# Graph layer with residual norm: part of the dense addition of a constant moves from VectorE to TensorE and ScalarE

**Profiler page.** How to read it: one execution, slowest core, us unless ns; L and a number is a source line. 1 busy time by engine, 2 the same in 40 slices (tenths; PEclk the granted TensorE clock), 3 DMA queues, 4 the chain that set the end, 5 groups by cost and what they waited for, 6 DMA issues and landing times.

```text
span 1274.6 us, 16668 instructions
## 1 busy us (share of the span) xinstructions
PE 755.4 (59%) x3665; PEld 511.0 (40%) x3665; DVE 1049.4 (82%) x3727; ACT 869.1 (68%) x2192; POOL 956.4 (75%) x995
## 2 busy tenths in 40 slices
PE   3775000021122222232219999999999999999991
PEld 1442000010011111121106776776667767766670
DVE  6999999999999999999976666666676666666673
ACT  3797887778778777788875555556555555665553
POOL 7777777777777777777767777777777777777775
PEclk9898555555566666666659999999999999999996
DMA  8577999999999999999862333333444334434321
GB/s 296 175 274 252 369 416 372 389 397 334 381 371 351 394 349 355 354 342 346 324 247 87 105 109 111 116 115 114 119 119 118 119 117 121 120 118 120 115 93 68
DMA packets 87516, 292.93 MB, mean 230 GB/s; under 512 B 29265, under 2 KB 43962, under 8 KB 62584
## 3 DMA queue, kind: packets, MB, share of 16 engines
q1 hardware_dynamic: 32072, 116.46, 26.3%
q10 hardware_dynamic: 14368, 102.81, 19.5%
q0 software_dynamic: 40976, 72.60, 18.7%
HBM read 168.19 MB, written 128.72 MB: 233 GB/s over the span
## 4 chain that ended last, share of the span: by engine, by line
DVE 48%; PE 41%; DMA 4%; POOL 3%; ACT 2%; issue 2%; SPq 0%; ACTq 0%; POOLq 0%; DVEq 0%
PE ps L911 22%; DVE bst L724 19%; DVE xy L690 16%; PE ps L883 7%; PE ps L872 7%; DVE mv L699 4%; DMA out_dram<-xd,six 3%; PE ps L896 3%; DVE oh_lo L668 3%; POOL out_dram L420 2%; PE ps L905 2%; ACT xy L471 1%; DVE oh_hi L666 1%; DVE rstd L733 1%; PE ps L863 1%
## 5 line engine op out<-in xcount | busy, mean ns | idle before, releaser
L409 POOL DMA_INDIRECT look<-degree_root_table,tix x394 | 373.0, 947 | 120.2 <-issue 120.2
L471 ACT ACTIVATE xy<-xy,nmr,rstd 128x256 f32<-128x256 f32 (+1 forms) x783 | 404.3, 587 | 72.4 <-DVE nmr L713 68.9
L911 PE MATMUL ps<-w_sb,ab 128*128 128x256 f32 x1584 | 386.0, 399 | 0.0
L872 PE MATMUL ps<-xs,match 128*1 128x256 f32 x394 | 123.8, 397 | 436.8 <-ACT xs L528 278.6
L911 PEld LDWEIGHTS ps<-w_sb,ab 128*128 128x128 f32 x1584 | 305.5, 198 | 65.3 <-issue 24.6
L724 DVE BATCH_NORM_STATS2 bst<-xy 128x6 f32<-128x256 f32 (+1 forms) x783 | 266.1, 401 | 0.0
L420 POOL DMA_INDIRECT out_dram<-xd,six x197 | 198.3, 1007 | 64.9 <-issue 53.6
L390 POOL DMA_INDIRECT xs<-in_x_dram,rix x197 | 194.6, 988 | 60.8 <-issue 57.3
L690 DVE TENSOR_TENSOR xy<-xy,ps 128x2048 f32<-128x2048 f32 x98 | 222.9, 2274 | 0.0
L401 POOL DMA_INDIRECT xd<-in_x_dram,rix x182 | 174.2, 957 | 55.5 <-issue 55.5
L872 PEld LDWEIGHTS ps<-xs,match 128*1 128x1 f32 x394 | 17.3, 80 | 488.9 <-issue 488.4
(11 more groups left out here) (81 smaller groups left out, 926.2 us busy)
## 6 DMA issues: line engine op xcount, KB each, us to landing
xy<-in_x_dram SPq DMA_DIRECT2D x97, 1024.0 KB, 8.8
out_dram<-xy ACTq DMA_DIRECT2D x97, 1024.0 KB, 8.4
kr<-edge_keys SPq DMA_DIRECT2D x99, 128.0 KB, 3.2
look<-degree_root_table,tix POOLq DMA_INDIRECT x394, 6.0
xs<-in_x_dram,rix POOLq DMA_INDIRECT x197, 2.9
out_dram<-xd,six POOLq DMA_INDIRECT x197, 2.4
xd<-in_x_dram,rix POOLq DMA_INDIRECT x182, 2.9
xy<-in_x_dram SPq DMA_DIRECT2D x1, 672.0 KB, 8.8
```

Of the source, the lines that this page charges most:

```text
L409: nc.gpsimd.indirect_dma_start(look[:, t, k:k + 1], None, table, bass.IndirectOffsetOnAxis(ap=tix[:, t, k:k + 1], axis=0)).then_inc(s_look ...
L471: ins = nc.scalar.activation(xy[0:pc, slot, r, :], xy[0:pc, slot, r, :], ACT.Identity, scale=rstd[0:pc, slot, r:r + 1], bias=nmr[0:pc, slo ...
L872: nc.tensor.matmul(ps_c, match[:, t // 2 % NM, t % 2, 0:1], xs[:, t % KX, :], start=True, stop=True).then_inc(s_csum, 1)
L911: last = nc.tensor.matmul(acc, ab[:, q % NA, m, h, k, :], w_sb[:, m, k, :], start=False, stop=(h == 1 and m == 1 and k == KB - 1))
```

**Old kernel.**

- median of 3 runs: 1277.41 us
- profiled execution: 1276.38 us, span 1274.6 us
- busy: VectorE, GpSimd, ScalarE, TensorE: 1049.4, 956.4, 869.1, 755.4 us
- dense stage: from the start to about 660 us
- VectorE busy, 410 to 480 us and 480 to 550 us: 70.00 of 70 us in both
- ScalarE busy there: 56.70 and 54.09 us
- TensorE busy there: 18.41 and 20.78 us
- granted clock of TensorE there: 0.60 in both
- DMA share there: 0.97 in both, 368 and 350 GB/s
- L690, the addition of the constant: x98, mean 2274 ns, 222.9 us
- additions of two plain chunks in turn: start at 235.88 and 241.35 us
- steps around a pair: additions start at 538.49, 548.34 and 553.81 us

**Computes.**

```python
def gnn(feat, W1, W2, b, src, dst):
    out_deg = jnp.maximum(segment_sum(ones, src, n), 1.0)
    in_cnt = segment_sum(ones, dst, n)
    t1 = feat @ W1
    msg = t1[src] + feat[src] * feat[dst] @ W2
    msg = msg / (jnp.sqrt(out_deg[src]) * jnp.sqrt(out_deg[dst]))[:, None]
    agg = segment_sum(msg, dst, n)
    embed = jnp.where(in_cnt[:, None] > 0, t1 + agg, 0) + b
    embed = leaky_relu(embed, negative_slope=0.01)
    return embed / jnp.maximum(norm(embed, axis=1), 1e-12)

out = layernorm(x + gnn(x, W1, W2, b, src, dst))
```

**Change tried.** In chunks 11 to 96 VectorE adds the constant to 6 of the 8 rows. For the last two rows TensorE sums the constant (three bf16 parts times ones) and the rows (times the identity) in a PSUM bank, and ScalarE copies the bank back over the rows at the start of its dense step; VectorE waits for that copy ahead of measuring the last three rows. The bank is one of the two that held the neighbour sums, so up to the last pair inside the dense stage those have only one. The three parts of the constant are made in the setup and GpSimd's first gathers wait for them; the bias is kept once and broadcast over both halves.

```diff
+    RT = 2
+    FIRST_T = LS + 4
...
-        bias3 = sb("bias3", [3, 2, D], BF16)
+        bias3 = sb("bias3", [3, 1, D], BF16)
+        cst3 = sb("cst3", [3, 1, D], BF16)
...
-        ps_s, ps_x, ps_c = ps[0:2], ps[2], ps[6][0:1, 0:D]
+        ps_x, ps_c = ps[2], ps[6][0:1, 0:D]
+        ps_t = ps[1]
+        both = pairs_in - 2
+        ps_s = [ps[0] if q <= both else ps[(q - both) % 2] for q in range(PAIRS)]
...
+        def with_t(c):
+            return FIRST_T <= c < CHUNKS
+        def count_t(c):
+            return c - FIRST_T + 1
...
+            sp.wait_ge(s_split_c, 1)
+            for k in range(3):
+                sp.dma_start(cst3[k:k + 1, 0, :], split_c[0:1, k, :]).then_inc(s_cst3, 16)
...
-            pool.wait_ge(s_bias3, 96)
+            pool.wait_ge(s_bias3, 48)
+            pool.wait_ge(s_cst3, 48)
...
+                if with_t(c):
+                    act.wait_ge(s_added_t, count_t(c))
+                    nc.scalar.activation(xy[:, c % NX, R - RT:R, :].rearrange("p r d -> p (r d)"), ps_t[:, :],
+                                         ACT.Copy).then_inc(s_copied_t, 1)
...
+            setup(nc.vector.tensor_copy(split_c[:, 0, :], ps_cst[0:1, 0, :]))
+            setup(nc.vector.tensor_tensor(split_f[:, 0, :], ps_cst[0:1, 0, :], split_c[:, 0, :], ALU.subtract))
+            setup(nc.vector.tensor_copy(split_c[:, 1, :], split_f[:, 0, :]))
+            setup(nc.vector.tensor_tensor(split_f[:, 1, :], split_f[:, 0, :], split_c[:, 1, :], ALU.subtract))
+            nc.vector.tensor_copy(split_c[:, 2, :], split_f[:, 1, :]).then_inc(s_split_c, 1)
...
-                    rows = xy[0:pc, slot, 0:rc, :]
-                    nc.vector.tensor_tensor(rows, rows, ps_cst[0:pc, :, :].to_broadcast([pc, rc, D]),
+                    ra = rc - RT if with_t(c) else rc
+                    rows = xy[0:pc, slot, 0:ra, :]
+                    nc.vector.tensor_tensor(rows, rows, ps_cst[0:pc, :, :].to_broadcast([pc, ra, D]),
                                             ALU.add).then_inc(s_added, 1)
...
+                    if last == R and with_t(c):
+                        dve.wait_ge(s_copied_t, count_t(c))
...
-                if h == 0 and q >= 2:
-                    pe.wait_ge(s_ab, q - 1)
+                if h == 0 and q >= 1:
+                    pe.wait_ge(s_ab, q if q <= both else q - 1)
+                    if q == both + 1:
+                        pe.wait_ge(s_copied_t, count_t(CHUNKS - 1))
...
+            def add_constant(c):
+                if count_t(c) > 1:
+                    pe.wait_ge(s_copied_t, count_t(c) - 1)
+                pe.wait_ge(s_load[c % NX], 16 * (c // NX + 1))
+                nc.tensor.matmul(ps_t[:, :], ones3[:, :], cst3[:, :, :].to_broadcast([3, RT, D]), start=True, stop=False)
+                nc.tensor.matmul(ps_t[:, :], ident[:, :], xy[:, c % NX, R - RT:R, :].rearrange("p r d -> p (r d)"),
+                                 start=False, stop=True).then_inc(s_added_t, 1)
...
                 if kind == "pair":
                     pair_step(n)
+                elif with_t(n + 1):
+                    add_constant(n + 1)
```

More of the change, by code:

```diff
@@ L170, in gnn_resnorm @@
             split_h = sb("split_h", [1, 3, D], BF16, stack=shared)
+            split_c = sb("split_c", [1, 3, D], BF16, stack=shared)
             rows_i = sb("rows_i", [P, 3, 2, P], I32, stack=shared)
@@ L222, in gnn_resnorm @@
         s_bias3 = sem("s_bias3")
+        s_split_c = sem("s_split_c")
+        s_cst3 = sem("s_cst3")
         s_first = sem("s_first")
@@ L236, in gnn_resnorm @@
         s_added = sem("s_added")
+        s_added_t = sem("s_added_t")
+        s_copied_t = sem("s_copied_t")
         s_bst = sem("s_bst")
@@ L335, in _ @@
             for k in range(3):
-                for h in range(2):
-                    sp.dma_start(bias3[k:k + 1, h, :], split_h[0:1, k, :]).then_inc(s_bias3, 16)
+                sp.dma_start(bias3[k:k + 1, 0, :], split_h[0:1, k, :]).then_inc(s_bias3, 16)
             sp.wait_ge(s_rows_f, 2)
@@ L763, in combine @@
                 turned = xdt[:, q % 2, :, :, :].rearrange(flat)
-                nc.vector.tensor_tensor(ab[:, q % NA, 0, :, :, :].rearrange(flat), ps_s[q % 2][:, :], turned, ALU.add)
-                nc.vector.tensor_tensor(ab[:, q % NA, 1, :, :, :].rearrange(flat), ps_s[q % 2][:, :], turned,
+                nc.vector.tensor_tensor(ab[:, q % NA, 0, :, :, :].rearrange(flat), ps_s[q][:, :], turned, ALU.add)
+                nc.vector.tensor_tensor(ab[:, q % NA, 1, :, :, :].rearrange(flat), ps_s[q][:, :], turned,
                                         ALU.mult).then_inc(s_ab, 1)
@@ L882, in sums @@
                     at = (h * KB + k) * P
-                    last = nc.tensor.matmul(ps_s[q % 2][:, at:at + P], xs[:, t % KX, k * P:(k + 1) * P],
+                    last = nc.tensor.matmul(ps_s[q][:, at:at + P], xs[:, t % KX, k * P:(k + 1) * P],
                                             match[:, q % NM, h, :], start=True, stop=True)
@@ L904, in products @@
                     pe.wait_ge(s_added, STEPS)
-                nc.tensor.matmul(ps_e[q][:, :], ones3[:, :], bias3[:, :, :].rearrange("p h d -> p (h d)"),
+                nc.tensor.matmul(ps_e[q][:, :], ones3[:, :], bias3[:, :, :].to_broadcast([3, 2, D]),
                                  start=True, stop=False)
@@ L927, in pair_step @@
                     products(q - 3)
+            def add_constant(c):
[5 more added lines that the diff above has]
+                                 start=False, stop=True).then_inc(s_added_t, 1)
             pe.wait_ge(s_w, 32)
-            pe.wait_ge(s_bias3, 96)
+            pe.wait_ge(s_bias3, 48)
+            pe.wait_ge(s_cst3, 48)
             pe.wait_ge(s_clip, 1)
```

**Estimate beforehand.** VectorE paced the dense stage from chunk 11, and ScalarE was to take over. The sum was 1277.4 - 15 + 23 + 1.5, less 3 if TensorE's clock stays up, about 1284 us, range 1261 to 1300.

**Outcome.** New time over old: 1.0218, so slower.

The changed kernel takes 1305.22 us, the median of 4 runs (1303.97 to 1305.94), beside 1277.39 us for the kernel before on the same chip: ratio 1.0218, interval 1.0201 to 1.0236. It is 27.8 us slower, and the time lies above the range of the prediction.

What follows compares the result with a forecast made beforehand.

Steps and rivals of the forecast that it cites:

- the lost bank: Pairs inside dense stage, from pair 2: ScalarE's second carry starts 2.3 to 2.6 us later; ten pairs make 23 us.
- A gain that was sized too low: Dense-stage chunks: about 0.2 us each over some 64 away from pairs, 13 us; 15 us in the sum.
- The plain chunks: Dense stage away from pairs: ScalarE needs about 5.28 us a chunk with the copy, VectorE 4.9, so ScalarE becomes the pace.
- That the loss stays because ScalarE is the pace: Around pairs inside the dense stage: with ScalarE as the pace, the late second carry's 2.3 us a pair is not regained.
- The clock: TensorE: 3 us less if the added matmuls keep its clock above the half level.
- The other side: Dense stage: ScalarE absorbs late carries, pairs under 1 us, chunks gain 0.3 us; about 1262 us; faster by over 0.2%: 0.36.
- The setup: Before the chunks: VectorE's setup work grows by about 1.5 us, added to the forecast time.
- The tail: Behind the dense stage: it keeps two banks of neighbour sums and its TensorE pace.

**Why the prediction was wrong.**

The direction was right, the size was not: 1284 us was forecast, with at most 1300, and 1305.22 us were measured. It was to be slower by some 7 us and is slower by 27.8. Two steps failed: a second wait behind each pair was left out (14.0 us), and the cost of the lost bank was sized too low (33.9 us in place of 23). A gain that was sized too low (22.7 us in place of 15) took back a part of the miss, by luck.

**The main cause** of the slower kernel is the bank of neighbour sums that TensorE's addition of the constant took from the pairs inside the dense stage. With that bank taken away and nothing else changed, the kernel before goes from 1276.55 to 1303.87 us, 27.3 us. That this equals the whole change is in part chance, since in the changed kernel the bank costs more and the rest wins. With the bank given back and still two rows on TensorE (the constant read from SBUF), the last addition of the dense stage starts at 635.0 us, 43.8 us sooner than in the changed kernel and 14.8 us sooner than in the kernel before. The whole time of that kernel, 1392.97 us, is set by GpSimd's look-ups and tells nothing of the pairs. With both banks kept, the constant in PSUM and one row in place of two on TensorE, the whole is faster: 1269.35 beside 1277.31 us. Two rows with both banks and the constant in PSUM were not run, so for two rows the dense stage alone speaks.

**The plain chunks** were forecast at 5.28 us, with ScalarE as the pace. The pace was right: ScalarE has no wait for VectorE left, and the chunk takes 5.13 us in place of 5.47. The figure did not follow from its own terms: 5.47 less 0.7 of slack plus a copy of 0.57 makes 5.34. In the trace the gap at the store's issue is 0.41 us and the copy holds ScalarE for 0.50 us before its next operation starts (237.72 to 238.22 us). The gain was put at 15 us in all and is larger. The measured loss of 29.0 us up to the last addition, and the terms of loss below (33.9, 14.0 and 3.8 us), leave 22.7 us of gain. It is under the 86 x 0.34 = 29 us of the plain pace. Some loads come late: the steps of chunks 13 and 14 take 5.79 and 6.80 us, and TensorE's additions there wait for the load. The first step behind pair 1 takes 6.96 us, though its sums still have a bank free. With the lost bank alone that step takes 5.48 us, and with both banks and two rows on TensorE 7.11 us, so it comes from the additions.

**The lost bank** was the right mechanism and was sized too low: ten pairs at 2.3 us, 23 us. The trace shows the chain that was described, with VectorE's combining product first, then TensorE's sums, turns and second carried row, and ScalarE waiting for the last. But ScalarE's second carry starts 3.96 us behind the end of that product, where it was 0.39 us before. That is 3.6 us later, and not 2.3 to 2.6. The step behind each pair costs 33.9 us over ten pairs. With both banks back and two rows on TensorE some 3 us stay there, behind pairs 2 to 5, so up to that much is not the bank's. What failed is the use of durations from another place: the sums at 1.16 us, the turns at 0.60 us and the carried row at 0.5 us belong behind the weight products, where TensorE had been working for over 6 us and the granted clock is 1.00. In the new place it has stood idle 2.77 us ahead of the sums, the granted clock from 530 to 538 us is 0.50, the 1.2 GHz level, and the same work takes 2.08, 1.06 and 1.01 us. From the first sum to the end of the carried row that is 3.88 us, 1.6 us over the 2.26 us used.

**A term was missing.** The addition for the chunk after next stands in TensorE's order behind the weight products of the pair. With the bank lost the products end so late that ScalarE's copy waits some 2.2 us (546.34 us), and a second step behind each pair is long: 14.0 us over ten pairs. With the products put behind that addition, and nothing else changed, these steps are plain and the kernel takes 1290.43 in place of 1305.22 us. The prediction had no such wait. It is mostly a consequence of the lost bank: with both banks back and two rows on TensorE the second steps behind pairs 2 to 11 are plain, and the last addition of the dense stage starts at 635.0 us, and at 637.0 us with the order changed as well. The queue can make the wait with both banks too: with one row on TensorE it lengthens the second steps behind three pairs, by 2.7 us in sum.

**That the loss stays because ScalarE is the pace** was only half the truth. In the kernel before with one bank VectorE is the pace and ScalarE has its slack, and 26.9 us are lost all the same: VectorE waits 28.3 us in sum for ScalarE's square root in the dense stage (2.5 us before). The slack of 0.7 us is about what lies between the two losses, 33.9 and 26.9 us over ten pairs. The rest is lost because the engine that sets the pace stands itself.

**The clock** was to give 3 us back if the added matmuls kept it above the half level. They did not: from 130 us to the last addition the mean granted clock is 0.57 before and after, though TensorE is busy 312.0 us there in place of 97.9, and in the tail it is 0.96 in both.

**The other side** that was named, ScalarE absorbing the late carry and the time falling to 1262 us, did not come. As long as one bank is missing, about 0.7 us of 3.4 a pair is absorbed.

**The setup** was put at 1.5 us. The first addition starts 0.9 us later and chunk 7's 3.8 us later (123.9 against 120.1 us). With one bank and the old setup it starts at 120.2 us, with the new setup in four more kernels between 121.6 and 123.2 us, and with the old setup but the constant in SBUF at 121.5 us; which part of it costs how much was not tried. **The tail** was forecast unchanged, and is: 625.3 against 624.8 us.

**What to carry to other kernels.**

A work step moved to an idle engine costs what it takes there and also the buffer it needs there: look first at whose double buffer pays for it, and whether the engine that sets the pace then waits in a round trip. A small fraction that fits beside something in a bank already in use (one row, half a bank, 8.0 us faster) was worth more here than a larger one that takes a whole bank (two rows, 27.8 us slower). Price a chain in the place where it will run: a TensorE step that comes after a wait is taken at the clock granted there, here about 1.8 times the duration read behind a long run of matmuls.

**What the runs showed of the hardware.**

An addition of two SBUF operands on VectorE holds up a look-up, an indirect transfer that GpSimd issues. With the constant read from SBUF in place of PSUM the addition itself stayed at 2.29 us. A look-up issued during it took 2.68 us and not 0.95 us, and in one run the kernel took 1437.09 in place of 1277.31 us although its dense stage was as long as before. The Trainium skill, "SBUF — State Buffer", section "Who interferes with whom", states that a VectorE instruction with two SBUF inputs contends with a GpSimd instruction that reads SBUF, which its indices make these look-ups do, and that one with at most one SBUF input, outside the modes that use both ports, does not. By that rule the place of the constant decides, and the traces agree: during the addition a look-up took 0.94 to 0.96 us with the constant in PSUM, and 2.68 us with it in SBUF.

The same eight matmuls of the neighbour sums took 2.08 us where the granted clock was 0.50 (the 1.2 GHz level, behind an idle time) and 1.16 us right behind the sixteen weight products, where it was 1.00.
